# Down projection of the experts: one float32 matmul a block in place of three on split operands

## The diff under test

Each block of the down projection is one matmul of float32 operands, the copied transposed block `hT` and `w2f` as it was loaded. The cast of the transposed block becomes a plain copy of the same size on ScalarE. The subtraction on VectorE is gone (80 instructions, five a tile), and so are the casts and subtractions of w2 (three each, on ScalarE and GpSimd). Readers of TR that were known by `hTl_ready` are known by `hT_ready`. The orders of the rest stay as they are.

```diff
-        w2h = sb("w2h", [P, NE + 1, HID], F32R)
-        w2l = sb("w2l", [P, NE + 1, HID], F32R)
...
-        hTh = sb("hTh", [P, 2, 2 * P], F32R)
-        hTl = sb("hTl", [P, 2, 2 * P], F32R)
+        hT = sb("hT", [P, 2, 2 * P])
...
-            def h_low(t, n):
-                w, k = width(n), n % 2
-                dve.wait_ge(hTh_ready, at(t, hTh_ready, n + 1))
-                V.tensor_tensor(hTl[:, k, 0:w], TR[:, 0:w], hTh[:, k, 0:w].bitcast(F32),
-                                ALU.subtract).then_inc(hTl_ready, 1)
...
-            def high_part_w2(n):
-                act.wait_ge(ld_ffn2, LOADS2)
-                S.copy(w2h[:, chunk2[n]], w2f[:, chunk2[n]]).then_inc(w2_hi, 1)
...
-                S.copy(hTh[:, k, 0:w], TR[:, 0:w]).then_inc(hTh_ready, 1)
+                S.copy(hT[:, k, 0:w], TR[:, 0:w]).then_inc(hT_ready, 1)
...
-            def low_part_w2(n):
-                pool.wait_ge(w2_hi, n + 1)
-                G.tensor_tensor(w2l[:, chunk2[n]], w2f[:, chunk2[n]], w2h[:, chunk2[n]].bitcast(F32), ALU.subtract).then_inc(w2_lo, 1)
...
             def down(t, m):
 
-                pe.wait_ge(hTl_ready, at(t, hTl_ready, m + 1))
+                pe.wait_ge(hT_ready, at(t, hT_ready, m + 1))
                 if m == 0 and t == 0:
-                    pe.wait_ge(w2_lo, 3)
+                    pe.wait_ge(ld_ffn2, LOADS2)
                     pe.wait_ge(gvd_ready, 2)
                 if m == 0 and t > 0:
                     pe.wait_ge(resC_ready, at(t, resC_ready, 0))
                 for e in range(width(m) // P):
                     ex = 2 * (m - 1) + e if m else NE
-                    for n, (a, w) in enumerate(((hTh, w2h), (hTl, w2h), (hTh, w2l))):
-                        last = T.matmul(ACC[:, 0:HID], a[:, m % 2, e * P:(e + 1) * P], w[:, ex],
-                                        start=(m == 0 and n == 0), stop=(m == NB - 1 and e == 1 and n == 2))
+                    last = T.matmul(ACC[:, 0:HID], hT[:, m % 2, e * P:(e + 1) * P], w2f[:, ex],
+                                    start=(m == 0), stop=(m == NB - 1 and e == 1))
                 last.then_inc(down_ps, 1)
```

More of the change, by code:

```diff
@@ L220, in decoder_layer @@
         wraw_ready, wround_ready, watt_ready = sem("wraw_ready"), sem("wround_ready"), sem("watt_ready")
-        w13_hi, w13_lo, w2_hi, w2_lo = sem("w13_hi"), sem("w13_lo"), sem("w2_hi"), sem("w2_lo")
+        w13_hi, w13_lo = sem("w13_hi"), sem("w13_lo")
         xrnd_ready, xq_ready = sig("xrnd_ready"), sig("xq_ready")
@@ L251, in decoder_layer @@
         h_ready, hT_ps = sig("h_ready", NB), sig("hT_ps", NB)
-        hTh_ready, hTl_ready, down_ps = sig("hTh_ready", NB), sig("hTl_ready", NB), sig("down_ps", NB)
+        hT_ready, down_ps = sig("hT_ready", NB), sig("down_ps", NB)
         resC_ready, bnC, varC_ready = sig("resC_ready"), sig("bnC"), sig("varC_ready")
@@ L323, in decoder_layer @@
         chunk13 = [(n // 2, slice(n % 2 * (COLS // 2), (n % 2 + 1) * (COLS // 2))) for n in range(WCHUNK)]
-        chunk2 = [slice(3 * n, 3 * n + 3) for n in range(3)]
         def part_tiles(part):
@@ L694, in turn @@
                 if t4 is not None:
-                    h_low(t4, 0)
                     times_up(t4, 1)
@@ L711, in turn @@
                     normalise_b(t3)
-                if t4 is not None:
-                    h_low(t4, 1)
                 if t1 is not None:
@@ L722, in turn @@
                     high_maxima_a(t1)
-                if t4 is not None:
-                    h_low(t4, 2)
-                if t1 is not None:
                     low_maxima_a(t1)
@@ L741, in turn @@
                     v_scales(1)
-                if t4 is not None:
-                    h_low(t4, 3)
-                if i == 4:
                     low_part_w13(1)
@@ L777, in turn @@
                     att_peak_eps(t1)
-                if t4 is not None:
-                    h_low(t4, 4)
                 if t3 is not None:
@@ L1035, in turn @@
                     ternary_out(3)
-                if i == 6:
-                    high_part_w2(2)
                 if t5 is not None:
@@ L1047, in turn @@
                     high_part_w13(0)
-                if i == 5:
-                    high_part_w2(1)
                 if i == 3:
@@ L1078, in turn @@
                     tanh_up(t3, 2)
-                if i == 4:
-                    high_part_w2(0)
                 if t2 is not None:
@@ L1220, in turn @@
                     rstd(t4, varB_ready, stB, epsB, powB, rstdB_ready)
-                if i == 6:
-                    low_part_w2(1)
                 if i == 4:
@@ L1225, in turn @@
                     context_ones()
-                if i == 6:
-                    low_part_w2(2)
                 if t0 is not None:
@@ L1231, in turn @@
                     selectors()
-                if i == 5:
-                    low_part_w2(0)
                 if t1 is not None:
@@ L1528, in turn @@
                 if t2 is not None:
-                    transpose_xq2(t2, reader((hTl_ready, t5, 5), (xqT_ready, t1, 1), (xTl_ready, t4, 1), (resA_ready, t3, 1)))
+                    transpose_xq2(t2, reader((hT_ready, t5, 5), (xqT_ready, t1, 1), (xTl_ready, t4, 1), (resA_ready, t3, 1)))
                 if t5 is not None:
@@ L1541, in turn @@
                     up(t4, 2)
-                    transpose_h(t4, 0, reader((resA_ready, t2, 1), (hTl_ready, t5, 5), (xqT_ready, t1, 1), (xTl_ready, t4, 1)))
+                    transpose_h(t4, 0, reader((resA_ready, t2, 1), (hT_ready, t5, 5), (xqT_ready, t1, 1), (xTl_ready, t4, 1)))
                 if t3 is not None:
@@ L1555, in turn @@
                 if t4 is not None:
-                    transpose_h(t4, 1, reader((hTl_ready, t4, 1)))
+                    transpose_h(t4, 1, reader((hT_ready, t4, 1)))
                 if t1 is not None:
@@ L1561, in turn @@
                     up(t4, 3)
-                    transpose_h(t4, 2, reader((hTl_ready, t4, 2)))
+                    transpose_h(t4, 2, reader((hT_ready, t4, 2)))
                 if i == 4:
@@ L1573, in turn @@
                     down(t4, 1)
-                    transpose_h(t4, 3, reader((hTl_ready, t4, 3)))
+                    transpose_h(t4, 3, reader((hT_ready, t4, 3)))
                 if i == 2:
@@ L1587, in turn @@
                 if t3 is not None:
-                    transpose_x2(t3, reader((hTl_ready, t4, 4), (resA_ready, t2, 1), (hTl_ready, t5, 5), (xqT_ready, t1, 1)))
+                    transpose_x2(t3, reader((hT_ready, t4, 4), (resA_ready, t2, 1), (hT_ready, t5, 5), (xqT_ready, t1, 1)))
                 if t1 is not None:
@@ L1597, in turn @@
                 if t0 is not None:
-                    transpose_xq(t0, reader((xTl_ready, t3, 1), (hTl_ready, t4, 4), (resA_ready, t2, 1), (hTl_ready, t5, 5)))
+                    transpose_xq(t0, reader((xTl_ready, t3, 1), (hT_ready, t4, 4), (resA_ready, t2, 1), (hT_ready, t5, 5)))
                 if i == 0:
@@ L1607, in turn @@
                 if t4 is not None:
-                    transpose_h(t4, 4, reader((xqT_ready, t0, 1), (xTl_ready, t3, 1), (hTl_ready, t4, 4)))
+                    transpose_h(t4, 4, reader((xqT_ready, t0, 1), (xTl_ready, t3, 1), (hT_ready, t4, 4)))
                     down(t4, 3)
```

## The computation

```python
for k in range(TOP_K):
    xs = xf * top_scores[:, k][:, None]
    h1 = jnp.einsum('td,ehd->teh', xs, w1)
    h3 = jnp.einsum('td,ehd->teh', xs, w3)
    h = jax.nn.silu(h1) * h3
    onehot = jax.nn.one_hot(sel_idx[:, k], NUM_EXPERTS, dtype=h.dtype)
    routed = routed + jnp.einsum('teh,te,edh->td', h, onehot, w2)   # the down projection
shared = jax.nn.silu(xf @ ws1.T) * (xf @ ws3.T) @ ws2.T
out = (shared + routed).reshape(bs, slen, dim)
```

## Where the time went without the edit

| | before |
|---|---|
| time, median of 3 runs | 437.89 us (437.83 to 438.36) |
| profiled execution: its time / its span | 438.52 us / 436.6 us |
| granted TensorE clock, mean | 0.976 |
| TensorE matmul busy | 390.7 us (89%), 5599 instructions |
| TensorE weight load busy | 324.7 us (74%) |
| VectorE busy | 352.9 us (81%), 1020 instructions |
| ScalarE busy | 275.3 us (63%), 654 instructions |
| GpSimd busy | 165.4 us (38%), 324 instructions |
| chain that ended last, TensorE's share | 81% |

### One profiled run, no edit

The page is one execution under the profiler, slowest core; times in us unless marked ns, Lnnn a source line. Parts: engine busy times, 40 slices in busy tenths (PEclk is TensorE's granted clock), DMA queues, the critical chain, the costliest instruction groups (busy, mean ns, idle before and its releaser), DMA issues.

```text
span 436.6 us, 14374 instructions
## 1 busy us (share of the span) xinstructions
PE 390.7 (89%) x5599; PEld 324.7 (74%) x5614; DVE 352.9 (81%) x1020; ACT 275.3 (63%) x654; POOL 165.4 (38%) x324
## 2 busy tenths in 40 slices
PE   0363869999999999999999999999999999999984
PEld 0252657788888888888888888888888888887863
DVE  4997775888888888978888888888888989877653
ACT  1236664767676776768586857676767768565532
POOL 7527643541614252433434341615242513222211
PEclk9999995799999999999999999999999999999998
DMA  8930000000000000000000000000000000000000
GB/s 275 376 137 0 2 2 2 2 4 2 2 16 2 14 4 14 2 16 3 2 15 2 15 2 15 2 14 4 14 2 14 4 14 3 14 3 14 2 12 25
DMA packets 6914, 11.58 MB, mean 27 GB/s; under 512 B 832, under 2 KB 5696, under 8 KB 6464
## 3 DMA queue, kind: packets, MB, share of 16 engines
q1 hardware_dynamic: 6848, 10.67, 6.9%
HBM read 8.57 MB, written 2.10 MB: 24 GB/s over the span
## 4 chain that ended last, share of the span: by engine, by line
PE 81%; DVE 2%; POOL 1%; ACT 1%; issue 1%; POOLq 0%; DVEq 0%
PE UP L1501 25%; PE ACC L1523 13%; PE PB L1472 8%; PE TR L1509 5%; PE PB L1440 4%; PE PA L1384 3%; PE PB L1457 3%; PE PB L1459 3%; PE PA L1371 2%; PE PB L1417 2%; PE PA L1355 2%; PE PB L1427 2%; PE PA L1373 2%; PE PA L1336 2%; PE PA L1343 2%; PE TR L1485 1%
## 5 line engine op out<-in xcount | busy, mean ns | idle before, releaser
L1010 ACT ACTIVATE th<-UP,gate_s 128x128 f32<-128x128 f32 x128 | 40.1, 366 | 40.2 <-PE UP L1501 40.2
L1186 POOL TENSOR_TENSOR rope<-rope_c,rope_s 128x256 f32<-128x256 f32 x16 | 13.9, 870 | 114.7 <-DVE rope_s L490 114.7
L1501 PE MATMUL UP<-w13h,xTh 128*128 128x512 f32 (+1 forms) x160 | 54.6, 423 | 0.9 <-DVE xTl L597 0.9
L569 DVE TENSOR_REDUCE mB<-PB 128x8 f32<-128x512 f32 x64 | 43.5, 691 | 11.2 <-PE PB L1440 11.0
L969 ACT ACTIVATE probsB<-PB,b_scale 128x512 f32<-128x512 f32 x64 | 44.0, 693 | 8.3 <-PE PB L1459 8.3
L1523 PE MATMUL ACC<-w2h,hTh 128*128 128x256 f32 x144 | 47.5, 330 | 0.9 <-DVE hTl L670 0.9
L1501 PE MATMUL UP<-w13l,xTh 128*128 128x512 f32 (+1 forms) x160 | 46.6, 373 | 0.0
L1501 PE MATMUL UP<-w13h,xTl 128*128 128x512 f32 (+1 forms) x160 | 46.6, 373 | 0.0
L1523 PE MATMUL ACC<-w2h,hTl 128*128 128x256 f32 x144 | 40.2, 279 | 0.0
L1523 PE MATMUL ACC<-w2l,hTh 128*128 128x256 f32 x144 | 40.2, 279 | 0.0
L645 DVE SCALAR_TENSOR_TENSOR ug<-th,UP 128x256 f32<-128x256 f32 (+1 forms) x80 | 31.1, 389 | 10.9 <-ACT th L1010 9.5
(11 more groups left out here) (175 smaller groups left out, 1089.4 us busy)
## 6 DMA issues: line engine op xcount, KB each, us to landing
w<-w SPq DMA_DIRECT2D x4, 512.0 KB, 10.1
out<-y SPq DMA_DIRECT2D x16, 128.0 KB, 1.7
x_all<-x SPq DMA_DIRECT2D x1, 1536.0 KB, 9.6
vB<-ctx_v SPq DMA_DIRECT2D x1, 1152.0 KB, 12.0
w2f<-w SPq DMA_DIRECT2D x1, 1024.0 KB, 6.8
x_all<-x SPq DMA_DIRECT2D x1, 512.0 KB, 6.0
c_all<-ctx SPq DMA_DIRECT2D x1, 512.0 KB, 10.4
watt<-wq SPq DMA_DIRECT2D x1, 256.0 KB, 2.7
```

The lines of the kernel that those rows point to most:

```text
L569: V.tensor_reduce(mB[:, k * 8:k * 8 + 8], heads(PB[k % 2][:], SEQ), axis=AX.X, op=ALU.max).then_inc(mB_done, 1)
L1010: last = S.activation(th[:, k, e * P:(e + 1) * P], UP[k][:, e * P:(e + 1) * P], ACT.Tanh, scale=gate_s[:, 1, ex:ex + 1] if n else 0.5)
L1501: last = T.matmul(UP[m % 2][:, 0:w_], a[:, t % 2, k], (w13h, w13l)[w][:, k, first:first + w_], start=(n == 0), stop=(n == 5))
```

## A guess before measuring

TensorE was taken to bound the kernel where the change acts: 144 dearer blocks add 11 to 16.5 us, taken as 14, less 1 us of waits, so 13 us more, 451 us, with a range of 447.5 to 454.5 us.

## On the chip

The edit cost 1.6% of the run time.

| | before | after |
|---|---|---|
| time, median | 437.86 us (437.48 to 438.36, 4 runs) | 444.39 us (444.15 to 445.79, 4 runs) |
| ratio after / before | | 1.0155, 95% interval 1.0131 to 1.0179 |
| profiled execution: its time / its span | 438.52 us / 436.6 us | 444.15 us / 442.4 us |
| granted TensorE clock, mean | 0.976 | 0.986 |

The kernel became slower by 6.5 us, 1.5%. The forecast of 451 us had the direction and twice the size.

What follows compares the result with a forecast made beforehand.

Steps and rivals of the forecast that it cites:

- The forecast of 451 us: Whole kernel: 13 us more than before, range 447.5 to 454.5 us; slower by over 0.2% given chance 0.93.
- TensorE bounds the kernel, and the freed engines change nothing in the steady turns: Down projection: TensorE makes 81% of the chain that ended last and sat idle only 0.9 us before 144 first matmuls.
- A float32 matmul is two records at half the pace of float32r: Down projection, read from attention's float32 matmuls: two records each, 0.81 ns a column where float32r has 0.45 ns.
- A block costs 0.43 to 0.47 us, in the middle 0.097 us more: Down projection: each block, 0.354 us before, costs 0.08 to 0.115 us more, 11 to 16.5 us over 144 blocks.
- the lower bound: Down projection block: 0.43 us, 512 columns' worth of the bare slope without overhead, 0.08 us more than before.
- The upper bound: Down projection block: 0.47 us, each float32 record stepping like a float32r one of 512 columns, 0.115 us more.
- 14 us: Down projection: the extra streaming taken for all 144 blocks, out of 11 to 16.5 us, before subtracting waits.
- the bare slope: Down projection block: time by columns streamed alone, 512 columns' worth without overhead, giving 0.43 us.
- The splitting of w2 frees engines that TensorE does not wait for, and all the relief is 1 us, in the last tile: First turns' w2 splitting and VectorE's 80 subtractions: removing both gives 1 us, nearly all in the last tile.
- The rows of idle time ahead of the down projection: Before the blocks' 144 first matmuls: TensorE sat idle 0.9 us in all, waiting for VectorE's `hTl`.
- No term for the clock: Whole kernel: the prediction summed only 14 us of streaming less 1 us of waits, with nothing for TensorE's clock.

## Looking back

### Why the prediction was wrong

The main cause of the measured outcome is TensorE's streaming. The change makes 144 blocks of the down projection dearer by 0.0726 us each, since a float32 matmul of 256 columns is two records of 0.215 us and replaces three float32r records of 0.118 us; in the turns, where TensorE is the bound, that is 0.653 us a turn (23.287 to 23.940 us) and 10.45 us over all blocks. With the matmul changed alone and all of the splitting kept as idle work, the kernel took 446.94 us beside 436.46 us, 10.5 us more. The net loss is 6.5 us. By the traces about 2.6 us came back in the first turns, 0.3 us of it before 70 us and the rest through a shorter stretch at half clock and, bound up with it, the missing splitting of w2; 1.2 us came back in the last tiles, where the missing subtraction shortened waits; and 0.7 us of the extra streaming lay in waits there.

- *TensorE bounds the kernel, and the freed engines change nothing in the steady turns.* Right. With the subtraction and GpSimd's splitting left out, and three float32r matmuls kept, the turn was 23.287 us, as before.
- *A float32 matmul is two records at half the pace of float32r.* Right. Read from records of 18 and 34 columns, it held for 256. With each matmul cut into two of 128 columns, twice the records cost only 0.173 us a turn, so the columns are what is paid.
- *A block costs 0.43 to 0.47 us, in the middle 0.097 us more.* This term of the sum was too large: it is 0.0726 us more, just under the lower bound, and over 144 blocks that is 3.5 us of the error of 6.6 us. The upper bound gave each float32 record the step of a float32r matmul of 512 columns, 0.235 us, and the prediction took a value near the middle, 14 us. The float32 record has 0.215 us, hardly more than its 512 column clocks at 2.4 GHz (0.213 us), while float32r spends 0.011 us above its 0.107 us at 256 columns and some 0.02 us at 512. An overhead was carried from one form to another; the bare slope was the better estimate. The Trainium skill, TensorE: Matmul & The Clock Gate, section "Wait — 56ns, not 53.3ns?", gives back-to-back matmuls N / 2.4 GHz and about 2.5 ns, 215.7 ns for 512 columns; the float32 records here agree with it for twice their columns (0.215 us), and the float32r ones, at 118 ns for 256, do not.
- *The splitting of w2 frees engines that TensorE does not wait for, and all the relief is 1 us, in the last tile.* This step failed. In the last tiles the missing subtraction was worth 1.2 us (with it put back alone, the way from the last turn's transpose of `mpA` to the end took 62.4 us instead of 61.2 us). In the first turns the splitting of w2 can cost another 0.9 us, through an engine that it does not run on. In the kernel with the matmul changed alone, GpSimd's subtraction of 768 columns held up a VectorE subtraction of 32 columns, which took 1.80 us instead of 0.18 us, and TensorE waited for it; with w2 not split the wait was gone. The Trainium skill, SBUF — State Buffer, section "Who interferes with whom", states that a VectorE instruction with two SBUF inputs contends with a GpSimd instruction that reads SBUF, and calls their shared port pair an exclusive lock; the trace agrees, 1.81 us beside 1.80 us. The rows of idle time ahead of the down projection, on which the prediction rested, could not show this wait, since it stands on another line of TensorE. Nor did any row of the profiled execution before: its VectorE subtraction took 1.40 us, but TensorE was at half clock there and came 0.9 us after it was done. The wait appears only where the clock is back earlier, so this term and the next are not independent.
- *No term for the clock.* In the profiled executions TensorE ran at half clock for 17 us before and for 10 us after, both ahead of the first down projection. The kernel with the matmul changed alone, which had all of the old splitting and a stretch of 10 us, gained 1.1 us on the kernel before there, once the blocks done so far are counted, and 0.3 us of lead is older; the kernel after gained another 0.3 us, as its full clock came back 0.65 us earlier. That the stretch comes from TensorE's idle time ahead of it is shown: with eleven extra matmuls in those waits, whose result nobody reads, it was gone, and the kernel before took 433.51 us instead of 436.46 us (the kernel after with the same extra matmuls still had 3.4 us of half clock in its slowest execution). Why the kernel after has the shorter stretch is not shown. The kernel before probably had it too in some executions, by its mean clock: its spans at 0.976 were 435.4 to 436.6 us, and at 0.980 to 0.991 they were 433.7 to 435.4 us. So this part of the 6.5 us may be a matter of the execution rather than of the change. On equal clocks the loss would be nearer to 7.5 us, an estimate from these spans, which the same two kernels with the extra matmuls in them, 433.51 and 440.62 us, fit loosely.

The terms in order, in the span: 10.45 us of streaming, less 0.7 us that fell in waits of the last tiles (33 blocks should have cost 2.4 us from the last turn's `mpA` on, and with the matmul changed alone they cost 1.7 us), less 1.2 us for the subtraction, less 0.9 us for w2, less 1.4 us of clock, less 0.3 us of lead before 70 us, is 5.95 us, where the two spans differ by 5.8 us. How the first turns' gain divides into 0.9 us for w2 and 1.4 us of clock depends on the order, as here by way of the kernel with the matmul changed alone: straight from the kernel before, whose TensorE never waited at this place, the 2.3 us are all there by the end of its stretch at half clock. All but the first rest on single traces, and the times do not bear out their sizes. With the subtraction put back alone the ratio to the kernel before was hardly above the change's own (1.0162 beside 1.0155, intervals of 0.7% and 0.5%), so its 1.2 us are seen in the trace and not in the times. With the splitting of w2 kept as well it was 1.0243, 0.8% more, or 3.5 us, where the traces show 0.9 us. What makes up the difference is open.

### What to carry to other kernels

Compare matmul forms by the step from start to start times the records of each, and by columns streamed: a float32 product pays four clocks a column, three float32r products three and a little, so one instruction in place of three can be the slower. Where one engine is the bound, its cost repeats exactly in every turn and can be read as the distance of one instruction over ten turns; what is left of the difference sits in the first and last turns and needs to be looked for there. Before calling work off the path, look for instructions of other engines that last far longer than others of their shape while it runs; the wait that they cause can be hidden by a slow clock in one execution and appear in the next.

### What the runs showed of the hardware

**A VectorE operation can be stretched tenfold by GpSimd, and it shows as busy time.** The sixteen subtractions for `mpB` before (ns min/median/max):

```profile
L579 DVE TENSOR_TENSOR mpB<-mB,mpB x16: 181/182/1402, 56.1 to 400.4; 128x32 bf16<-128x32 f32 x16
```

And after, with no GpSimd work on w2:

```profile
L575 DVE TENSOR_TENSOR mpB<-mB,mpB x16: 179/182/194, 56.4 to 406.7; 128x32 bf16<-128x32 f32 x16
```

The maximum beside the median is the only sign of it in the kernel before: 1402 ns here, 1805 ns in the kernel with the matmul changed alone, where TensorE also waited 0.73 us for it.

**The mean granted clock hides a half clock at the start.** The page gives full clock up to 64 us in the kernel before. But these matmuls of one loop, with two of 64 columns between each pair, start 0.21 us apart at 53 us:

```profile
52.71 0.29 PE L1371 MATMUL PA<-mTA,selA 128*128 128x128 bf16 x1
...
52.92 0.29 PE L1371 MATMUL PA<-mTA,selA 128*128 128x128 bf16 x1
```

The same loop in a steady turn, 0.12 us apart:

```profile
261.83 0.22 PE L1371 MATMUL PA<-mTA,selA 128*128 128x128 bf16 x1
...
261.95 0.22 PE L1371 MATMUL PA<-mTA,selA 128*128 128x128 bf16 x1
```

In the traces the first full clock is recorded between 48.9 and 59.5 us, by execution, and the latest of these belongs to an execution of the kernel after with the eleven extra matmuls, 445.16 us where its others took 439.12 to 440.64 us. Differences of 1 or 2 us between single executions of this kernel mean little unless these stretches are compared first.
